# A four-stage "sandwich" on eight cores: the down step, the start of the scan and the attention sum of a hand-ordered kernel rearranged

## The chip, the cores and the metric

The kernel runs as one program on the eight cores of one Trainium2 chip. Every core executes the same instructions on its own inputs. The time of a run is that of the slowest core, in device microseconds (us). Engines are named as the profile does: PE (matrix products and transposes), PEld (PE's weight loads, which overlap products), DVE, ACT and POOL (operations on SBUF and PSUM), SP (issues the DMA transfers here). Results of PE land in PSUM, eight banks of 128 x 512 fp32.

## The reference

The input x is 4 x 1024 x 128 (batches, tokens, channels). Four stages follow each other, each wrapped the same way:

```python
x = x + layernorm(attention(layernorm(x)))   # L0 attention
x = x + layernorm(mixture0(layernorm(x)))    # L0 ffn
x = x + layernorm(ssm(layernorm(x)))         # L1 attention
x = x + layernorm(mixture1(layernorm(x)))    # L1 ffn

# attention: 16 heads of 8, causal and linear, running sums over tokens
q, k = elu(z @ Wq.T + bq) + 1, elu(z @ Wk.T + bk) + 1;  v = z @ Wv.T + bv
kv = cumsum(k[..., :, None] * v[..., None, :], tokens);  o = einsum(q, kv) @ Wo.T + bo
# mixture0: 16 experts of 64, top 2 by softmax scores, and a shared one of 128
h = (z @ W1_up) * silu(z @ W1_gate);  out = sum_e cw[:, e] * (h_e @ W2_e) + shared
# ssm: residual r (its input), rmsnorm, 256 inner channels, 16 states each
x = silu(causal_conv4(rms(r) @ in_w.T));  delta = softplus(x @ Wd1.T @ Wd2.T + b)
h_t = exp(delta_t * A) * h_(t-1) + delta_t * x_t * B_t;  y_t = h_t . C_t      # 1024 steps
out = r + ((y + x * W_D) * silu(rms(r) @ skip_w.T)) @ out_w.T
# mixture1: 8 experts of 341, top 2, silu(z @ w1) * (z @ w2) @ w3
```

## The kernel before, in words

**Who computes what.** A batch has 1024 tokens, eight tiles of 128, in two groups of four tiles (512 tokens). Core 2b + h owns half h of batch b. The attention and the first mixture run over both groups on each core, because the sums and the scan need the first half; a core's first half of tokens is group 0, its own half is group 1. In the SSM stage the first half's state is not scanned: since only its last state is needed, the sum over its tokens of delta x B times a power of the decay is formed (`power_product`, `gather`, with an `accum_out` into `entry`) for each of the N = 16 states. The own half is scanned by DVE (`scan_step`, two channel halves of 128 x 512 for each state, L1307). The last mixture runs over the own half alone. No core talks to another.

**The order of work.** Each engine runs its steps in the order of a table, `ORDER`, written out by hand for `act`, `dve`, `pe` and `pool` (L97 to L262); each step is a function that waits on semaphores and issues its instructions. No planner stands behind it, so a step that waits holds back all that follows on its engine.

**A mixture block.** `moe_block` (PE) makes two 128 x 512 products, gate and up, each as three fp32r products (L1432, L1433, L1436) of a high and a low part of both `z` and the weights. ACT takes the silu of the gate (L832), DVE multiplies it with up (`product`, L1211). The routing weight of a block's experts is spread over partitions by PE (`spread_row`, L1493) into the bank M_ROW, copied by ACT (`copy_row`, L815, `cwB`), and multiplied in by POOL (`weigh`, L633, `weighted`). ACT rounds the result (`high`, L823), DVE takes the difference (`low`, L1202), both into `a`, and `down` (PE) makes three fp32r products of `a` and the weights' parts, accumulated in M_SUM. The first mixture has 9 blocks for each of two groups (8 of them routed), the last one 22 blocks, all routed. Weights come in pieces of three blocks into `raw`, are rounded by ACT and their low parts taken by POOL (L695) or, after the first 9 blocks of the last mixture, by DVE.

**The scan's preparation.** After the first mixture DVE closes statistics, POOL forms scales (`scan_scales`, L575 to L587), DVE normalizes four tiles to `zs` (L1222), PE transposes them, the four taps of the convolution with `in_w` are eight fp32 products (`ssm_prep` part 3), ACT takes silu, small products make the inputs of delta, B and C, and delta is a softplus of ACT, DVE and POOL parts (parts 8 to 11). Meanwhile POOL multiplies `mpow` (ACT, L920) by `mdx` for each n (L664), PE spreads a row of B (L1599), and DVE gathers (L1292).

**The end of a stage.** `end` on DVE takes layer norm statistics of `ys`, centers it (L1018), POOL takes the deviation, DVE multiplies and adds to `X` and takes the next stage's statistics. Warming products (`warm`, L1356) multiply constants into an unused bank.

## Time and profile before

| | us |
|---|---|
| three runs, slowest core | 341.36, 335.85, 327.08; median 335.85 |
| profiled execution, its own time | 327.55 |
| its span, on the slowest core | 325.8 (the eight cores: 317.7 to 325.8) |
| busy in the span: PE, DVE, ACT, POOL | 253.0 (78%), 249.1 (76%), 185.4 (57%), 212.2 (65%) |
| PEld | 144.2 (44%) |

The page has the span in 40 slices of 8.1 us, each digit the busy tenths of one:

```profile
PE   3799988789966989049890669887889589999960
DVE  5278897979886879782767689999858657899844
ACT  1665326569464782437869547656513357877630
POOL 3579771475285433958894999899735837676742
```

Read it from left to right: attention fills six slices, the first mixture the next eight or nine, then slices 15 to 23 prepare the scan, DVE's row of nines is the scans, and PE's row of nines near the end is the last mixture.

### The profile page before, as it was taken

What the parts mean: (1) busy time and instruction counts of PE and PEld (TensorE: products, weight loads), DVE (VectorE), ACT (ScalarE), POOL (GpSimd) and SP (SyncE); (2) the same over time, 40 slices, a digit from 0 to 9 for tenths busy, and PEclk for the clock granted to TensorE, in tenths of its full rate; (3) what the DMA queues carried; (4) which work ended last, traced back from release to release, by engine and by line L of the source; (5) the groups of instructions that cost most, each with busy time, mean ns of one, the idle gap of its engine ahead of it and who ended that gap; (6) DMA issues with size and microseconds to landing.
All of it is one profiled execution on the core that took longest, in us unless ns stands there. A gap on an engine that the chain in (4) does not pass through costs nothing. (4 is left out here: it accounts for less than half of the span.)

```text
span 325.8 us, 3556 instructions; the slowest of 8 cores (317.7 to 325.8 us)
## 1 busy us (share of the span) xinstructions
PE 253.0 (78%) x901; PEld 144.2 (44%) x901; DVE 249.1 (76%) x518; ACT 185.4 (57%) x358; POOL 212.2 (65%) x173
## 2 busy tenths in 40 slices
PE   3799988789966989049890669887889589999960
PEld 1245545566644544023330224333335367777730
DVE  5278897979886879782767689999858657899844
ACT  1665326569464782437869547656513357877630
POOL 3579771475285433958894999899735837676742
PEclk9899998999998999759995658996999989999987
DMA  5940000000000000000000000000026112020001
GB/s 129 258 98 2 2 0 0 0 4 0 0 3 0 0 1 0 0 2 0 0 1 0 0 1 0 2 0 1 0 66 225 19 57 72 12 86 0 1 0 33
DMA packets 6458, 8.76 MB, mean 27 GB/s; under 512 B 2147, under 2 KB 5027, under 8 KB 6438
## 3 DMA queue, kind: packets, MB, share of 16 engines
q1 hardware_dynamic: 6438, 8.53, 9.4%
q8 instruction: 7, 0.11, 0.1%
q14 instruction: 13, 0.11, 0.1%
HBM read 8.27 MB, written 0.26 MB: 26 GB/s over the span
## 5 line engine op out<-in xcount | busy, mean ns | idle before, releaser
L633 POOL TENSOR_TENSOR weighted<-product,cwB 128x512 f32<-128x512 f32 x38 | 53.5, 1420 | 29.0 <-DVE a L1202 15.8
L664 POOL TENSOR_TENSOR mdB<-mpow,mdx 128x1024 f32<-128x1024 f32 x16 | 37.2, 2363 | 10.7 <-DVE mdx L1276 4.5
L1599 PE MATMUL PS<-mparts,pickr 128*128 128x512 f32 x48 | 25.0, 589 | 22.4 <-DVE mdB L1292 13.3
L1356 PE MATMUL PS<-onesb 128*128 128x512 bf16 x141 | 38.5, 431 | 4.9 <-DMA carry<-in_carry 4.9
L1307 DVE TENSOR_TENSOR_SCAN mh<-PS,entry,mdB 128x512 f32<-128x512 f32 x32 | 38.3, 1259 | 1.5 <-POOL mdB L676 1.4
L676 POOL TENSOR_TENSOR mdB<-mdx,ys 128x1024 f32<-128x1024 f32 x16 | 37.4, 2355 | 2.2 <-ACT ys L941 2.2
L1202 DVE TENSOR_TENSOR a<-weighted,a 128x512 fp32r<-128x512 f32 x40 | 31.3, 804 | 7.9 <-ACT a L823 7.5
L1432 PE MATMUL PS<-z,wsplit 128*128 128x512 f32 x80 | 35.7, 446 | 1.9 <-DVE product L1211 1.9
L1608 PE MATMUL PS<-mP,ident 128*128 128x512 f32 x64 | 31.7, 640 | 1.9 <-DVE mP L1316 1.9
L1436 PE MATMUL PS<-z,wsplit 128*128 128x512 f32 x80 | 32.4, 405 | 1.0 <-POOL z L618 1.0
L1433 PE MATMUL PS<-z,wsplit 128*128 128x512 f32 x80 | 32.1, 401 | 0.0
L1292 DVE SCALAR_TENSOR_TENSOR mdB<-PS,mdB 128x512 f32<-128x512 f32 x32 | 20.4, 686 | 14.4 <-PE PS L1599 9.6
L823 ACT ACTIVATE a<-weighted 128x512 fp32r<-128x512 f32 x40 | 24.6, 629 | 11.7 <-POOL weighted L633 10.5
L932 ACT ACTIVATE PS<-mdl,aneg 128x512 f32<-128x512 f32 x32 | 21.8, 691 | 16.1 <-DVE mh L1307 16.1
L1211 DVE TENSOR_TENSOR product<-PS,silu 128x512 f32<-128x512 f32 x40 | 26.2, 682 | 5.3 <-PE PS L1436 3.1
L832 ACT ACTIVATE silu<-PS 128x512 f32<-128x512 f32 x40 | 22.9, 593 | 8.3 <-PE PS L1436 6.7
L920 ACT ACTIVATE mpow<-mlate,aneg 128x512 f32<-128x512 f32 x32 | 20.6, 711 | 10.3 <-DVE mlate L1283 8.6
L1356 PEld LDWEIGHTS PS<-onesb 128*128 128x128 bf16 x141 | 14.9, 109 | 24.5 <-issue 7.7
L1599 PEld LDWEIGHTS PS<-mparts,pickr 128*128 128x128 f32 x48 | 9.8, 218 | 34.8 <-DVE mdB L1292 17.0
L695 POOL TENSOR_TENSOR wsplit<-raw,wsplit 128x384 fp32r<-128x384 f32 x18 | 17.7, 1003 | 9.5 <-ACT wsplit L784 9.5
L1432 PE MATMUL PS<-a,wsplit 128*128 128x512 f32 x40 | 18.6, 466 | 3.0 <-DVE a L1202 2.8
L1608 PEld LDWEIGHTS PS<-mP,ident 128*128 128x128 f32 x64 | 13.0, 206 | 17.2 <-issue 13.1
(190 smaller groups left out, 559.7 us busy)
## 6 DMA issues: line engine op xcount, KB each, us to landing
raw<-in_wm SPq DMA_DIRECT2D x10, 576.0 KB, 6.1
X<-in_x SPq DMA_DIRECT2D x2, 256.0 KB, 4.3
wtaps<-in_taps_wide SPq DMA_DIRECT2D x1, 512.0 KB, 4.5
out_x<-X SPq DMA_DIRECT2D x2, 128.0 KB, 1.9
wqkv<-in_wqkv SPq DMA_DIRECT2D x1, 192.0 KB, 3.7
raw<-in_wm SPq DMA_DIRECT2D x1, 192.0 KB, 2.3
wskip<-in_wskip SPq DMA_DIRECT2D x1, 128.0 KB, 5.5
win<-in_win SPq DMA_DIRECT2D x1, 128.0 KB, 5.1
```

The costliest lines, as they stand in the source:

```text
L633: pool.tensor_tensor(buf["weighted"][:, kk % 2, :], buf["product"][:, kk % PRODUCTS, :], w, ALU.mult)\
L664: pool.tensor_tensor(mdB[:, n % 3], mpow[:, n % DECAYS], mdx[:, 0], ALU.mult)\
L676: pool.tensor_tensor(mdB[:, kk % 3], mdx[:, 1], mBs[n % 2].rearrange("p (o t) -> p o t", o=1).to_broadcast([P, 2, GW]), ALU.mult).then_inc ...
L1202: dve.tensor_tensor(buf["a"][:, kk % 3, 1, :], buf["weighted"][:, kk % 2, :], buf["a"][:, kk % 3, 0, :].bitcast(F32), ALU.subtract).then_i ...
L1211: dve.tensor_tensor(buf["product"][:, kk % PRODUCTS, :], bank(M_UP[kk % 2]), buf["silu"][:, kk % 2, :], ALU.mult)\
L1307: dve.tensor_tensor_scan(mh[:, n % 3, h, :], bank(S_DEC[h]), mdB[:, kk % 3, h, :], entry[:, h, n:n + 1], ALU.mult, ALU.add).then_inc(MAM[" ...
L1356: mm(bank(k), onesb[:, :], onesb[:, :].rearrange("p (o t) -> p o t", o=1).to_broadcast([P, 4, P]), start=True, stop=True)
L1432: mm(dst, w[0], x[:, 0], start=start, stop=False)
L1433: mm(dst, w[1], x[:, 0], start=False, stop=False)
L1436: return mm(dst, w[0], x[:, 1], start=False, stop=stop)
L1599: return mm(bank(k), pickr[:, j:j + 1].to_broadcast([P, P]), mparts[:, g, :], start=True, stop=True)
L1608: r = mm(bank(S_SUM[h]), ident[:, :], mP[:, weighed_slot(n), h, :], start=False, stop=(n == ADDED[-1]))
```

## The change

It rewrites several steps and the order table with them.

- **Down step.** `weigh` moves from POOL to DVE, reads the row straight from its PSUM bank and writes over the product (`hidden`). `copy_row`, `high` and `low` are gone. `down` is one fp32 product of `hidden` and the unsplit weights in `raw`, so two weights of a block are split instead of three (256 wide), all low parts by POOL. A slot of `raw` is free only once its blocks were added, and loads for the last mixture start once the first one's blocks were added.
- **Epilogues.** Statistics are read from PSUM; centering goes from DVE to ACT as a bias (`mvn`), and so do the normalizations `zm` and `zs`. `scan_scales` has three POOL operations instead of eight.
- **Gathers.** For n = 0, 3, 6, 9 (`SUMMED`) ACT writes the power to PSUM, and DVE multiplies B's row with `mdx` (`weigh_row`); POOL forms the other twelve. The second half's delta no longer needs POOL.
- **Attention.** The first tile has its own load. Products of Q, K and V alternate between two banks. The addition of `ao` is part of an accumulation on PE. Nine and seven warming products run ahead of the wait for the identity.
- **Skip and output.** The skip projection moves behind most of the scans. The last state is weighed, added, gated and projected by halves. PE adds the residual to the output's banks with a product by the identity.

The core of the diff, without the order table. Loads and scales:

```diff
                 if c < SLOTS:
 
-                    sp.wait_ge(MAM["half_scanned"], 2 * N)
+                    sp.wait_ge(F[0]["block_added"], GROUPS * BLK0)
                 else:
-                    sp.wait_ge(*low_weights(1, PIECE * (c - SLOTS + 1) - 1))
+                    sp.wait_ge(F[1]["low_weights_ready"], PIECE * (c - SLOTS + 1))
+                    sp.wait_ge(F[1]["block_added"], PIECE * (c - SLOTS + 1))
...
-                n = 8 * g
-                pool.wait_ge(x_ready[SSM], g + 1)
-                pool.tensor_tensor(mt[:, 0], rs, rs, ALU.mult).then_inc(step, 1)
-                pool.tensor_tensor(mt[:, 1], mv[:, :, 0], mneg[:, :], ALU.mult).then_inc(step, 1)
+                step, n = MAM["scale_step"], 3 * g
+                out3 = [mr[:, i, GT * g:GT * g + GT] for i in range(2)]
+                pool.wait_ge(ep[MOE0], EP * (g + 1))
+                if due(g):
+                    pool.wait_ge(step, n)
+                pool.tensor_tensor(mt[:, :], group(MV[SSM], g)[:, :, 0], mneg[:, :], ALU.mult).then_inc(step, 1)
+                pool.wait_ge(MAM["scale_input"], g + 1)
+                pool.tensor_tensor(out3[0], vs[:, g], mhalf[:, :], ALU.pow).then_inc(step, 1)
                 pool.wait_ge(step, n + 2)
-                pool.tensor_tensor(mt[:, 2], mt[:, 0], mv[:, :, 1], ALU.mult).then_inc(step, 1)
-                pool.tensor_tensor(out3[2], mt[:, 1], rs, ALU.mult).then_inc(step, 1)
-                pool.wait_ge(step, n + 4)
-                pool.tensor_tensor(mt[:, 3], mt[:, 2], eps4[:, :], ALU.add).then_inc(step, 1)
-                pool.wait_ge(step, n + 5)
-                pool.tensor_tensor(mt[:, 4], mt[:, 3], mhalf[:, :], ALU.pow).then_inc(step, 1)
-                pool.wait_ge(step, n + 6)
-                pool.tensor_tensor(out3[0], mt[:, 4], rs, ALU.mult).then_inc(step, 1)
-                pool.wait_ge(step, n + 7)
```

Statistics' centering and `zs` on ACT:

```diff
-                act.activation(ys(ATTN, g), bank_tiles(7), ACT.Copy).then_inc(ys_ok[ATTN], 1)
+                act.wait_ge(ep[ATTN], EP * g + 3)
+                for t in range(GT):
+                    r = act.activation(ys(ATTN, g)[:, t, :], bank_tiles(7)[:, t, :], ACT.Identity,
+                                       bias=mvn[:, ATTN, GT * g + t:GT * g + t + 1])
...
             def ssm_prep(g, part):
+                if part == 0:
+                    act.wait_ge(MAM["scale_step"], 3 * (g + 1))
+                    if due(g):
+                        act.wait_ge(MAM["ln_transposed"], g)
+                    for t in range(GT):
+                        i = act_norm(zs[:, t, :], GT * g + t, 1, mr[:, 0, GT * g + t:GT * g + t + 1])
+                    i.then_inc(MAM["ln_ready"], 1)
```

Down step (DVE, then PE):

```diff
-                dve.tensor_tensor(buf["product"][:, kk % PRODUCTS, :], bank(M_UP[kk % 2]), buf["silu"][:, kk % 2, :], ALU.mult)\
+                if due(kk - HIDDEN + 1):
+                    dve.wait_ge(f["block_added"], kk - HIDDEN + 1)
+                dve.tensor_tensor(buf["hidden"][:, kk % HIDDEN, :], bank(M_UP[kk % 2]), buf["silu"][:, kk % 2, :], ALU.mult)\
                    .then_inc(f["product_ready"], 1)
 
+            def weigh(m, g, k):
+
+                f, kk, i = F[m], kth(m, g, k), nth((MOE0, MOE1)[m], g)
+                dve.wait_ge(f["product_ready"], kk + 1)
+                dve.wait_ge(f["row_ready"], ROWS[m] * i + sum(first <= k for first in FIRSTS[m]))
+                h = buf["hidden"][:, kk % HIDDEN, :]
+                dve.tensor_tensor(h, bank(M_ROW), h, ALU.mult).then_inc(f["weighted_ready"], 1)
...
             def down(m, g, k):
                 f, kk, B, i = F[m], kth(m, g, k), BLKS[m], nth((MOE0, MOE1)[m], g)
-                pe.wait_ge(f["low_ready"], kk + 1)
+                s, b = slot_of(k)
+                if k < len(HOLDS[m]):
+                    pe.wait_ge(f["weighted_ready"], routed_before(m, g, k) + 1)
+                else:
+                    pe.wait_ge(f["product_ready"], kk + 1)
...
-                split_product(bank(M_SUM), weights(k, 2), buf["a"][:, kk % 3], start=(k == 0), stop=(k == B - 1))\
+                mm(bank(M_SUM), raw[:, s, b, 2, :], buf["hidden"][:, kk % HIDDEN, :], start=(k == 0), stop=(k == B - 1))\
                     .then_inc(f["block_added"], 1)
```

Powers (ACT) and gathers (DVE):

```diff
+                    if n in SUMMED:
+                        if n == SUMMED[0]:
+                            act.wait_ge(F[0]["product_ready"], GROUPS * BLK0)
+                        else:
+                            act.wait_ge(MAM["half_gathered"], 2 * SUMMED[SUMMED.index(n) - 1] + 2)
+                        power_to = bank(S_POWER[h])
...
 
-                dve.wait_ge(MAM["powers_weighed"], n + 1)
-                dve.wait_ge(MAM["b_spread"], n + 1)
+                if n in SUMMED:
+                    dve.wait_ge(MAM["row_weighed"], SUMMED.index(n) + 1)
+                else:
+                    dve.wait_ge(MAM["powers_weighed"], PRODUCTS.index(n) + 1)
+                    dve.wait_ge(MAM["b_spread"], n + 1)
                 for h in range(2):
-                    dve.scalar_tensor_tensor(mdB[:, n % 3, h, :], bank(S_B[n % 2]), 1.0, mdB[:, n % 3, h, :],
+                    if n in SUMMED:
+                        dve.wait_ge(MAM["power_ready"], 2 * n + h + 1)
+                    dve.scalar_tensor_tensor(mdB[:, n % 3, h, :],
+                                             bank(S_POWER[h] if n in SUMMED else S_B[n % 2]), 1.0, mdB[:, n % 3, h, :],
                                              ALU.mult, ALU.mult, accum_out=entry[:, h, n:n + 1])\
                        .then_inc(MAM["half_gathered"], 1)
+
+            def weigh_row(n):
+
+                dve.wait_ge(MAM["delta_x_ready"], 2)
+                dve.wait_ge(MAM["b_spread"], n + 1)
+                if n >= 3:
+                    dve.wait_ge(MAM["half_gathered"], 2 * (n - 2))
+                dve.tensor_tensor(mdB[:, n % 3],
+                                  bank(S_B[n % 2]).rearrange("p (o t) -> p o t", o=1).to_broadcast([P, 2, GW]),
+                                  mdx[:, 0], ALU.mult).then_inc(MAM["row_weighed"], 1)
```

Output, gate and residual:

```diff
-            def gate(u):
-                at = columns(SSM, u)
-                dve.wait_ge(MAM["state_added"], N)
+                for hs in ((0, 1), (1, 2)) if n == N - 1 else ((0, 2),):
+                    c = bank(S_C[n % 2]).rearrange("p (o t) -> p o t", o=1)
+                    dve.tensor_tensor(mP[:, weighed_slot(n), hs[0]:hs[1]], mh[:, n % 3, hs[0]:hs[1]],
+                                      c.to_broadcast([P, hs[1] - hs[0], GW]), ALU.mult).then_inc(MAM["dve_c_ready"], 1)
+
+            def gate(h):
+                dve.wait_ge(MAM["state_added"], N + h)
                 dve.wait_ge(MAM["skip_silu_ready"], 2)
-                dve.tensor_tensor(myg[:, :, at], PS[:, 6:8, at], myg[:, :, at], ALU.mult).then_inc(MAM["gated_ready"], 1)
...
+            def ssm_out(h):
+                pe.wait_ge(MAM["gated_ready"], h + 1)
+                for u in range(UNITS):
+                    n = [t % GT for t in tiles(SSM, u)]
+                    for t in n:
                         r = mm(PS[:, S_PREP[1][u], t * P:t * P + P], myg[:, h, t * P:t * P + P], wout[:, h, :],
-                               start=(h == 0), stop=(h == 1))
-                r.then_inc(MAM["out_proj_ready"], 1)
-
...
+            def add_residual(u):
+                n = [t % GT for t in tiles(SSM, u)]
+                pe.wait_ge(MAM["residual_ready"], 1)
+                pe.wait_ge(MAM["half_scanned"], 2 * N)
+                mm(PS[:, S_PREP[1][u], columns(SSM, u)], ident[:, :],
+                   ys(SSM, 1)[:, n[0]:n[-1] + 1, :].rearrange("p t d -> p (t d)"), start=True, stop=False)
+
```

Attention's sum on PE:

```diff
             def transpose_output(i):
-                pe.wait_ge(ATT["o_ready"], i + 1)
-                pe.wait_ge(ATT["lnT_copied"], min(i + 4, TILES))
+
+                q, o = i % 2, bank(6, P)
                 if due(i):
                     pe.wait_ge(ATT["oT_copied"], i)
-                pe.transpose(bank(0, P), ao[:, i % 2, :], ident[:, :]).then_inc(ATT["o_transposed"], 1)
-
...
-                if due(i):
                     pe.wait_ge(ATT["qT_copied"], i + 1)
                     pe.wait_ge(ATT["state_masked"], i)
-                    pe.wait_ge(ATT["o_ready"], i)
-                    r = mm(bank(6, P), aqT[:, q, :], asm[:, :], start=True, stop=True)
-                if i == TILES - 1:
-                    r.then_inc(ATT["state_added"], 1)
-                else:
-                    pe.wait_ge(ATT["v_copied"], i + 1)
-                    pe.wait_ge(ATT["feature_ready"], i + 1)
-                    mm(bank(5, P), aphi[:, q, P:2 * P], av[:, q, :], start=(i == 0), stop=True,
-                       skip_group_check=True).then_inc(ATT["state_added"], 1)
+                    mm(o, asm[:, q, :], aqT[:, q, :], start=True, stop=False)
+                pe.wait_ge(ATT["o_ready"], i + 1)
+                mm(o, ao[:, q, :], ident[:, :], start=(i == 0), stop=True).then_inc(ATT["o_transposed"], 1)
```

Three places in the order of instructions follow. The first is **PE in the last mixture**, at its first rows of the routing weights and first down step. Before, a row (`cwT` by `pickmb`) is followed by the three products of a down step, then by the blocks (`z` by `wsplit`):

```order
L1493 MATMUL PS<-cwT,pickmb 128x512
L1432 MATMUL PS<-a,wsplit 128x512
L1433 MATMUL PS<-a,wsplit 128x512
L1436 MATMUL PS<-a,wsplit 128x512
L1432 MATMUL PS<-z,wsplit 128x512
L1433 MATMUL PS<-z,wsplit 128x512
L1436 MATMUL PS<-z,wsplit 128x512
```

With the change:

```order
L1532 MATMUL PS<-hidden,raw 128x512 x2
L1516 MATMUL PS<-cwT,pickmb 128x512
L1454 MATMUL PS<-z,wsplit 128x512
L1455 MATMUL PS<-z,wsplit 128x512
L1458 MATMUL PS<-z,wsplit 128x512
L1454 MATMUL PS<-z,wsplit 128x512
```

A down step is one fp32 product, and no row or block stands between its first two.

The second is **DVE in the scan's preparation**, from the first half's delta on (`mdx`, `mlate`), before:

```order
L1273 SCALAR_TENSOR_TENSOR mdx<-mdl,carry,mxs 128x512 x2
L1283 SCALAR_TENSOR_TENSOR mlate<-one,mdl 128x512 x2
L1222 TENSOR_SCALAR zs<-X,mr 128x128 x4
L1292 SCALAR_TENSOR_TENSOR mdB,entry<-PS,mdB 128x512 x18
L1240 TENSOR_TENSOR mparts<-PS,mparts 32x512
L1292 SCALAR_TENSOR_TENSOR mdB,entry<-PS,mdB 128x512 x4
L1247 TENSOR_SCALAR mxb<-PS,bd2 128x512 x2
L1253 TENSOR_SCALAR mw<-mab 128x1024
L1261 TENSOR_TENSOR mxb<-mxb,mw 128x1024
L1267 TENSOR_TENSOR mdl<-mxb,mlog 128x512 x2
L1276 TENSOR_TENSOR mdx<-mdl,mxs 128x512 x2
L1292 SCALAR_TENSOR_TENSOR mdB,entry<-PS,mdB 128x512 x10
```

With the change:

```order
L1288 SCALAR_TENSOR_TENSOR mdx<-mdl,carry,mxs 128x512 x2
L1298 SCALAR_TENSOR_TENSOR mlate<-one,mdl 128x512 x2
L1323 TENSOR_TENSOR mdB<-PS,mdx 128x1024
L1312 SCALAR_TENSOR_TENSOR mdB,entry<-PS,mdB 128x512 x6
L1323 TENSOR_TENSOR mdB<-PS,mdx 128x1024
L1312 SCALAR_TENSOR_TENSOR mdB,entry<-PS,mdB 128x512 x6
L1323 TENSOR_TENSOR mdB<-PS,mdx 128x1024
L1312 SCALAR_TENSOR_TENSOR mdB,entry<-PS,mdB 128x512 x4
L1242 TENSOR_TENSOR mparts<-PS,mparts 32x512
L1312 SCALAR_TENSOR_TENSOR mdB,entry<-PS,mdB 128x512 x2
L1323 TENSOR_TENSOR mdB<-PS,mdx 128x1024
L1312 SCALAR_TENSOR_TENSOR mdB,entry<-PS,mdB 128x512 x6
```

The four `zs` are gone from DVE, and multiplications of B's row (L1323) stand among the gathers (L1312; L1292 before).

The third is **POOL ahead of its power products**. `vx` and RS2 belong to the statistics of the SSM stage, `mt` and `mr` are the scales. Before:

```order
L551 TENSOR_TENSOR vx<-MV2,eps4 128x4
L553 TENSOR_TENSOR RS2<-vx,mhalf 128x4
L575 TENSOR_TENSOR mt<-RS2 128x4
L576 TENSOR_TENSOR mt<-MV2,mneg 128x4
L578 TENSOR_TENSOR mt<-mt,MV2 128x4
L579 TENSOR_TENSOR mr<-mt,RS2 128x4
L581 TENSOR_TENSOR mt<-mt,eps4 128x4
L583 TENSOR_TENSOR mt<-mt,mhalf 128x4
L585 TENSOR_TENSOR mr<-mt,RS2 128x4
L587 TENSOR_TENSOR mr<-mt,mr 128x4
L664 TENSOR_TENSOR mdB<-mpow,mdx 128x1024 x13
L653 TENSOR_TENSOR mxb<-mxb,mab 128x1024
```

With the change:

```order
L564 TENSOR_TENSOR mr<-mt,mr 128x4
L535 TENSOR_TENSOR vx<-mvy,eps4 128x4
L537 TENSOR_TENSOR rsy<-vx,mhalf 128x4
L560 TENSOR_TENSOR mt<-MV2,mneg 128x4
L562 TENSOR_TENSOR mr<-vs,mhalf 128x4
L564 TENSOR_TENSOR mr<-mt,mr 128x4
L535 TENSOR_TENSOR vx<-MV2,eps4 128x4
L537 TENSOR_TENSOR RS2<-vx,mhalf 128x4
L571 TENSOR_TENSOR mr<-mt,RS2 128x4
L623 TENSOR_TENSOR mxn<-mxn,carry 128x3
L633 TENSOR_TENSOR mdB<-mpow,mdx 128x1024 x12
```

The scales of the second half stand ahead of RS2, in three operations, and the twelve products stand in one piece, without `mxb`.

## Rows read from the trace of the kernel before

**Rows 1.** Engine time by stretch: us; busy and instructions per engine; clock, DMA, GB/s.
```profile
0.00:52.10 52.10, 42.39 (x151) 21.64 (x151) 36.02 (x94) 23.17 (x70) 34.39 (x39) 0.93 0.32 76
52.10:120.00 67.90, 57.31 (x236) 37.30 (x234) 55.27 (x143) 46.23 (x89) 33.90 (x39) 0.97 0.00 1
120.00:189.10 69.10, 41.58 (x135) 18.79 (x136) 47.85 (x113) 41.02 (x62) 49.79 (x31) 0.80 0.00 0
189.10:239.60 50.50, 42.51 (x95) 19.16 (x95) 49.29 (x42) 29.80 (x49) 44.16 (x19) 0.84 0.00 0
239.60:260.40 20.80, 15.49 (x72) 8.19 (x72) 12.55 (x39) 5.56 (x13) 14.05 (x18) 0.99 0.39 119
260.40:310.70 50.30, 49.03 (x203) 36.46 (x203) 40.91 (x71) 36.54 (x71) 31.74 (x23) 0.97 0.11 38
310.70:325.80 15.10, 4.67 (x14) 2.68 (x13) 7.21 (x19) 3.04 (x7) 4.15 (x6) 0.74 0.06 18
```

**Rows 2.** PE in order of time, last mixture: start, us, engine, line, operation.
```profile
280.61 0.39 PE L1436 MATMUL PS<-z,wsplit 128*128 128x512 f32 x1
280.84 0.40 PE L1432 MATMUL PS<-z,wsplit 128*128 128x512 f32 x1
```

**Rows 3.** PE in order of time, attention: two fp32 products and what follows.
```profile
37.76 1.88 PE L1367 MATMUL PS<-akv,tri 128*128 128x512 f32 x4
39.48 1.67 PE L1356 MATMUL PS<-onesb 128*128 128x512 bf16 x7
```

**Rows 4.** Groups by line and form: busy us, mean ns, idle before, releaser.
```profile
L633 POOL TENSOR_TENSOR weighted<-product,cwB 128x512 f32<-128x512 f32 x38 | 53.5, 1420 | 29.0 <-DVE a L1202 15.8 <-issue 8.3 <-ACT cwB L815 4.6
...
L664 POOL TENSOR_TENSOR mdB<-mpow,mdx 128x1024 f32<-128x1024 f32 x16 | 37.2, 2363 | 10.7 <-DVE mdx L1276 4.5 <-ACT mpow L920 3.6 <-DVE mdB L1292 2.6
...
L1202 DVE TENSOR_TENSOR a<-weighted,a 128x512 fp32r<-128x512 f32 x40 | 31.3, 804 | 7.9 <-ACT a L823 7.5
L1211 DVE TENSOR_TENSOR product<-PS,silu 128x512 f32<-128x512 f32 x40 | 26.2, 682 | 5.3 <-PE PS L1436 3.1 <-ACT silu L832 2.2
...
L1292 DVE SCALAR_TENSOR_TENSOR mdB<-PS,mdB 128x512 f32<-128x512 f32 x32 | 20.4, 686 | 14.4 <-PE PS L1599 9.6 <-POOL mdB L664 4.7
...
L695 POOL TENSOR_TENSOR wsplit<-raw,wsplit 128x384 fp32r<-128x384 f32 x18 | 17.7, 1003 | 9.5 <-ACT wsplit L784 9.5
...
L1316 DVE TENSOR_TENSOR mP<-mh,PS 128x1024 f32<-128x1024 f32 x11 | 13.0, 1206 | 1.2 <-issue 1.1
...
L1018 DVE TENSOR_SCALAR ys<-ys,mvy 128x128 f32<-128x128 f32 x24 | 6.2, 311 | 0.3
...
L1183 DVE TENSOR_SCALAR zm<-X,MV,RS 128x128 f32<-128x128 f32 x12 | 4.3, 415 | 0.8 <-POOL RS L553 0.8
...
L653 POOL TENSOR_TENSOR mxb<-mxb,mab 128x1024 f32<-128x1024 f32 x1 | 2.8, 2789 | 0.0
...
L1091 DVE TENSOR_TENSOR ao<-PS,ared 128x128 f32<-128x128 f32 x7 | 2.0, 291 | 0.2
...
L850 ACT ACTIVATE ys<-X,mr,RS 128x128 f32<-128x128 f32 x4 | 1.6, 478 | 0.0
```

**Rows 5.** DVE in order of time, from the first mixture's end to the output.
```profile
128.45 0.38 DVE L999 BATCH_NORM_AGGREGATE MV<-bnx 128x2 f32<-128x6 f32 x4
...
135.68 7.19 DVE L1222 TENSOR_SCALAR zs<-X,mr 128x128 f32<-128x128 f32 x4 [2.10 <-POOL mr L587]
...
189.07 1.28 DVE L1307 TENSOR_TENSOR_SCAN mh<-PS,entry,mdB 128x512 f32<-128x512 f32 x1 [1.44 <-POOL mdB L676]
...
247.10 0.49 DVE L1009 BATCH_NORM_STATS2 bny<-ys 128x6 f32<-128x128 f32 x2
```

**Rows 6.** POOL in order of time: its first power products.
```profile
135.59 6.94 POOL L664 TENSOR_TENSOR mdB<-mpow,mdx 128x1024 f32<-128x1024 f32 x3
```

**Rows 7.** PE in order of time: the transposes ahead of the second convolution.
```profile
142.93 1.11 PE L1427 MATMUL PS<-ident,zs 128*128 128x128 f32 x4 [12.51 <-DVE zs L1222]
```

**Rows 8.** DMA issues of the page: KB each, median us to landing.
```profile
raw<-in_wm SPq DMA_DIRECT2D x10, 576.0 KB, 6.1
```

739 lines of the change are left out of this document (376 added, 363 removed), and 22 rows, old and new, of the table ORDER.

## The prediction, as it was made

> **What bounds the kernel now.** I read the table of engine time by stretch first, cut at the kernel's own joints: attention (to 52.1 us), the first mixture (to 120.0), the preparation of the scan (to 189.1), the scans (to 239.6), their output up to the last mixture's first block (to 260.4), that mixture (to 310.7) and the tail [rows 1]. In each, the reader should look for the engine that is nearly full. In the last mixture it is PE: 49.03 of 50.3 us. In the scans it is DVE: 49.29 of 50.5. In the first mixture PE has 57.31 of 67.9, no engine is full, and hand-offs cost the rest. In the preparation **none** is: PE 41.58, DVE 47.85, POOL 49.79 of 69.1. That is a chain, and chains can be cut. So I then read that stretch in order of time: DVE closes the statistics of the first mixture's result at 128.45 + 0.38 = 128.83 [rows 5], POOL does eight tiny operations until its first product at 135.59 [rows 6], DVE spends 7.19 us on four normalizations `zs` [rows 5], and only at 142.93 can PE transpose them [rows 7]. From 135.59 on POOL forms 16 power products of 2363 ns, and `mxb` in 2.79 us on top [rows 4].
>
> **Attention and start.** The change frees DVE of seven additions `ao` (7 x 0.29 = 2.0), of centering (0.311 each, 4 here, overlapping; I take 0.9) and of `zm` (4 here; 4.3/12 x 4 = 1.4) [rows 4]. That is 4.3 us ahead of the first block. ACT takes over four activations of about 0.48 for each set of four tiles (L850) [rows 4]; its load here is 23.17 of 52.1 [rows 1], which hides them. If it did not, they would cost what they save. The first tile now comes by a transfer of its own and its shift needs no other tile, and the products of Q, K, V alternate between two banks. No row shows a one-tile load; I bound it by 0 and by 4, and take 2. Since PE, DVE and POOL are all below 83% here, part of the 4.3 turns into idle time; together **-6** (0 to -9). What is late next is POOL's `akv`, one per tile.
>
> **First mixture and last mixture: the down step.** Each block's down product was three fp32r matmuls with starts 0.23 apart [rows 2], 0.70 us; it becomes one fp32 product of two records. The nearest rows: two such products (4 records, 37.76) are over when the next matmul starts at 39.48, so 0.86 each [rows 3]. I take 0.86; the ends are 0.70, if the fp32 form were no dearer than three passes, and 0.94, four starts of [rows 2]. PE thus pays 0.16 x 40 = **+6.4 us**, 2.9 in the first mixture's 18 blocks and 3.5 in the last one's 22. By the Trainium skill (FP8 and Floating Point Precision, TensorE Precision Notes) true fp32 takes four passes through the array, a rule that speaks for the upper end: 3.2 us more over 40 blocks.
>
> Against it stands the shorter chain behind a product: POOL's weighing (1420 ns), ACT's high part, DVE's low part (804) become one DVE multiplication from PSUM, which I price at the 656 ns of `product` (26.2/40) [rows 4]. ACT also stops copying rows. DVE's load per block is unchanged within 0.2 us, minus 13 splits that go to POOL, which is free of all weighing. First mixture: idle PE time is 67.9 - 57.31 = 10.6 us; I let the shorter chain take back 4.4 of it, so 2.9 - 4.4 = **-1.5** (+4 to -6). Last mixture: PE is full, so +3.5; its tail held PE idle for 10 of 15.1 us [rows 1], with POOL, ACT, DVE in series for the last blocks. The chain loses about 1.3 + 0.6 = 1.9 and a centering, and four downs instead of six are left: -3.5. Net **0** (-2 to +5). The down step now reads `raw` itself, so a slot's transfer starts only after its last down; a 576 KB piece lands in 6.1 us at the median [rows 8], and three to four blocks of 2.3 us lie between: hidden, but only just.
>
> **Preparation of the scan.** Two chains. (a) The statistics: centering no longer stands ahead (-0.8), POOL does one power and one product instead of eight steps (6.8 to about 1.5), ACT normalizes in 4 x 0.478 = 1.9 instead of DVE's 7.19. Transposes start at 120.0 + 8.0 + 3.7 = 131.7, not 142.9, **-11** on this chain. (b) That gain is only collected if POOL's queue ends earlier. Four of the 16 products (n = 0, 3, 6, 9) go to DVE as row x delta, one operation from PSUM of 1024 columns, price 1206 ns (L1316) [rows 4], and `mxb` leaves POOL. POOL's work falls from 16 x 2.36 + 2.8 = 40.6 to 12 x 2.36 = 28.4. Walking the two queues: DVE's gathers n = 0, 1 run early, then wait for the convolution (8 fp32 products of 0.86, 6.9, ahead of row 2 in PE's queue) until about 20.7 us after the mixture's end; from there POOL is the slower one, with each product waiting for the gather two before it, and its 12th ends at 46, the first input product at 48.4. The delta of the second half comes at 48.2, since its queue position is behind gather 14. I put the first scan at 52 after the mixture's end, where it was 69.1 (189.07) [rows 1, 5]: **-17** (-10 to -22). DVE's own sum there, 32 gathers (20.4), 4 x 1.2, 7.8 for the delta of the second half (12 operations of 512 columns at about 0.65) and 11 before its first row, is 44 of 52, so it does not bind. The skip projection (two fp32 products on PE, its silu and two table loads on ACT) leaves this stretch; the 37 warming matmuls stay.
>
> **Scans.** The counts are equal: 32 scans, 11 products on DVE, 16 + 5 on POOL, 32 additions on PE. PE gains the skip (2 x 0.86) and two residual matmuls of half the columns (0.9), and loses six warming ones; it stood at 42.51 of 50.5. POOL gets splits, 256 wide instead of 384, at the end. **0** (-2 to +4).
>
> **From the last scan to the first block.** 20.8 us [rows 1]. The last state by halves lets the gate of half 0 run while half 1 is added, and the output product starts with half 0; statistics come straight from PSUM, without the addition of the residual, which PE has put in before. First statistics were at 247.10, 7.5 after 239.6 [rows 5]; I get 2 x 0.66 for the last product's halves, 0.86 for the addition of half 1, 0.66 for its gate, 0.45 for half of a 512-column output product, and 1 for five hand-offs, an estimate: 4.3 to 4.6, so -3. Two centerings and `zm` leave DVE (-1.3). Weights are loaded and split during the scans, so POOL's low part `z` is not behind two splits of 1.0 (L695) [rows 4] (-1.2): **-5.5** (-3 to -7). Cover: if POOL's eight splits of some 0.7 are not done, 2 come back. The table load for the skip's silu runs beside the last scan; uncovered, it would put the gate back by its length.
>
> **Sum.** -6 - 1.5 - 17 + 0 - 5.5 + 0 = -30 against the profiled execution: 327.55 - 30 = 297.6, a span of 295.8. The median of the three runs, 335.85, is 8.3 above that execution, the lowest, 327.08, beside it; for the median after I add about 1.5 and say **299 us**.
>
> **The rivals.**
> A. Only half of the preparation's gain comes: the order of ACT, which carries 32 powers, the exponentials and now the normalizations and both PSUM copies for delta, makes POOL wait; -8 instead of -17, and the first mixture gives back PE's 2.9 unhidden: 299 + 9 + 4.4 = 312. For it: DVE waits there already by PE's rows and by POOL. Against: two table loads and the skip leave ACT. 0.16.
> B. **Slower.** The weights' row is no longer copied, so one bank passes between PE (row) and DVE (weigh) for each of 38 routed blocks, in PE's queue, with blocks behind it. If PE stood still for row 0.39 + weigh 0.66 + two hand-offs, 1.2 us, in each, that is +46, so 345. It ends above the present time only if more than 30/38 = 0.8 us per block is exposed. The order against it: between a row and the next lie a block or downs of 0.9 to 2.3 us. 0.04.
> C. The start and the mixtures yield their upper bounds: -9, -6, -22 make 285 to 289. 0.05.
> D. The forecast, 0.65, with its own range 289 to 306.
> E. The forecast, but a down product costs 0.94, as four starts of 0.235 would: +3.2, so 302, inside D's range. For it: the fp32 form gives PE two records of which each may hold two passes. Against: the rows' 0.86. 0.10. The Trainium skill's four passes (same page and section) are this case.
>
> By these, range **288 to 314**: it leaves out half of C, B, and A's upper part. A measurement of this kernel tells about 2% from no change, 6.7 us, so faster means below 329.2 against the median, 321 against the profiled execution: D, E, C and nearly all of A: **0.92**; within 2% **0.04**; slower **0.04**.
>
> **What will show it.** In the changed kernel's stretches: PE's transposes of `zs` within 12 us of the last down step; the first scan 50 to 54 after it; a down product of 0.86 between starts; the last mixture at 50 us or a little more with PE full; statistics under 5 us behind the last scan. It is wrong if the first scan is more than 60 us behind the mixture, if PE's rows wait for DVE's `hidden` by more than 10 us in all, or if PE waits for `raw`.

## The result, and the profile after

| | before | changed |
|---|---|---|
| runs, us | median 335.85 (327.08 to 341.36) | median **295.92** (295.76 to 296.74) |
| ratio | 1 | **0.907**, 95% interval 0.902 to 0.911 |
| profiled execution / its span | 327.55 / 325.8 | 295.76 / 293.7 |

The ratio compares runs in the faster state alone, 296.7 with 327.2 us, and so leaves out those of the kernel before at 336 to 341. The forecast was 299 with a range of 288 to 314, so the number is in it. The sum behind it is not right, though: two of its terms were far off and one was missing, and they cancelled. The page of the changed kernel, on its slowest core: span, busy time by engine, then, in tenths for 40 slices, PE, POOL and the granted clock.

```profile
span 293.7 us, 3233 instructions; the slowest of 8 cores (279.9 to 293.7 us)
...
PE 255.7 (87%) x825; PEld 140.0 (48%) x825; DVE 212.9 (73%) x471; ACT 158.8 (54%) x334; POOL 145.1 (49%) x135
...
PE   7899899999999996936626899899999999999990
...
POOL 3689570141110045869779998999441002213002
PEclk9999999999999999865555788888888888888897
```

PE now has 87% of the span, with nines throughout the first mixture (slices 7 to 14), where 7 and 6 stood among them, and POOL, free of the weighing, is nearly idle there. But PEclk, the granted clock of PE, falls to 5 in the preparation of the scan and then reads 8 almost to the end, where the kernel before read mostly 9. The list of cores (span, mean granted clock) says whose that is:

```profile
core 0: 293.7 us, clock 0.852
core 1: 293.5 us, clock 0.852
core 2: 280.3 us, clock 0.935
core 3: 286.1 us, clock 0.915
core 4: 279.9 us, clock 0.919
```

Cores 0 and 1 are over 13 us longer than cores 2 and 4, with the same instructions. The stretches of core 4 follow, cut at its first block, last down step, first scan, last scan, first block of the last mixture and its last down step. ([rows 1] has the last two of these joints at 260.4 and 310.7, but the first block and the last down step stand at 258.7 and 316.8 there.)

```profile
0.00:43.60 43.60, 39.23 (x165) 22.01 (x165) 32.97 (x82) 25.97 (x91) 31.41 (x43) 1.00 0.35 91
43.60:99.60 56.00, 55.31 (x213) 33.07 (x210) 45.90 (x131) 31.31 (x58) 8.84 (x14) 1.00 0.00 1
99.60:152.30 52.70, 33.99 (x91) 14.36 (x90) 41.70 (x110) 41.57 (x73) 36.85 (x22) 0.74 0.09 34
152.30:202.00 49.70, 42.33 (x94) 19.13 (x94) 49.40 (x42) 33.63 (x57) 48.96 (x25) 0.86 0.00 0
202.00:217.70 15.70, 15.08 (x74) 8.43 (x73) 7.54 (x30) 4.20 (x12) 8.35 (x16) 1.00 0.01 2
217.70:271.80 54.10, 53.40 (x194) 33.62 (x193) 32.41 (x65) 20.31 (x39) 9.49 (x14) 1.00 0.15 48
271.80:279.90 8.10, 0.74 (x5) 0.40 (x4) 2.96 (x14) 1.91 (x6) 1.79 (x4) 0.72 0.11 32
```

Against the same core of the kernel before, whose stretches last 51.4, 67.0, 68.6, 49.2, 19.7, 58.2 and 8.9 us, read from its timeline in the same way, the seven differences are -7.8, **-11.0**, -15.9, +0.5, -4.0, -4.1 and -0.8: -43 us, not -30. Cores differ by some us in these stretches; the differences of the eight cores' medians stand in the table of the prediction's steps. In the second row PE is busy for 55.31 of 56.00 us; in [rows 1] it was 57.31 of 67.90. On core 0 of the changed kernel the output and the last mixture take longer, 19.4 and 61.5 us, at a granted clock of 0.81 and 0.82:

```profile
204.50:223.90 19.40, 19.31 (x78) 10.62 (x76) 7.53 (x30) 4.34 (x13) 9.21 (x17) 0.81 0.00 1
223.90:285.40 61.50, 61.21 (x193) 39.04 (x193) 32.39 (x65) 20.41 (x39) 9.30 (x14) 0.82 0.14 42
```

### The profile page after: what moved, and what is told of

It reads as the page before. It is cut to its first block, busy times and chain, and to the rows that moved or that the text cites. A ratio compares the mean times of both kernels' runs of the same rounds, so it can differ in the third digit from the quotient of the medians.

```text
span 293.7 us, 3233 instructions; the slowest of 8 cores (279.9 to 293.7 us)
## 1 busy us (share of the span) xinstructions
PE 255.7 (87%) x825; PEld 140.0 (48%) x825; DVE 212.9 (73%) x471; ACT 158.8 (54%) x334; POOL 145.1 (49%) x135
## 4 chain that ended last, share of the span: by engine, by line
PE 63%; ACT 13%; DVE 9%; issue 6%; POOL 6%; DMA 1%; SPq 0%; POOLq 0%; DVEq 0%; ACTq 0%
PE PS L1532 13%; PE PS L1641 7%; PE PS L1454 7%; PE PS L1455 6%; PE PS L1458 6%; ACT mpow L927 4%; PE PS L1391 4%; PE PS L1380 3%; DVE mh L1338 3%; PE PS L1516 3%; PE PS L1631 2%; POOL mdB L633 1%; ACT PS L927 1%; ACT L688 1%; PE PS L1449 1%
## 5 line engine op out<-in xcount | busy, mean ns | idle before, releaser
L1631 PE MATMUL PS<-mparts,pickr 128*128 128x512 f32 x48 | 27.8, 648 | 20.2 <-DVE mdB L1312 14.8
L664 POOL TENSOR_TENSOR wsplit<-raw,wsplit 128x256 fp32r<-128x256 f32 x31 | 21.8, 730 | 43.6 <-ACT wsplit L758 43.6
L1532 PE MATMUL PS<-hidden,raw 128*128 128x512 f32 x80 | 42.1, 644 | 0.0
L1454 PE MATMUL PS<-z,wsplit 128*128 128x512 f32 x80 | 40.2, 502 | 0.3 <-ACT silu L800 0.3
L1224 DVE TENSOR_TENSOR hidden<-PS,hidden 128x512 f32<-128x512 f32 x38 | 25.7, 686 | 17.7 <-PE PS L1516 17.6
L1215 DVE TENSOR_TENSOR hidden<-PS,silu 128x512 f32<-128x512 f32 x40 | 27.3, 684 | 15.1 <-PE PS L1458 10.6
L1455 PE MATMUL PS<-z,wsplit 128*128 128x512 f32 x80 | 33.3, 416 | 0.0
L1458 PE MATMUL PS<-z,wsplit 128*128 128x512 f32 x80 | 33.2, 415 | 0.0
L633 POOL TENSOR_TENSOR mdB<-mpow,mdx 128x1024 f32<-128x1024 f32 x12 | 28.1, 2360 | 8.8 <-ACT mpow L927 7.2
L1631 PEld LDWEIGHTS PS<-mparts,pickr 128*128 128x128 f32 x48 | 11.1, 244 | 36.4 <-DVE mdB L1312 19.1
L1312 DVE SCALAR_TENSOR_TENSOR mdB<-PS,mdB 128x512 f32<-128x512 f32 x32 | 20.5, 687 | 9.1 <-POOL mdB L633 5.1
L1380 PE MATMUL PS<-onesb 128*128 128x512 bf16 x93 | 24.8, 427 | 1.6 <-DVE bias L1056 1.6
L1532 PEld LDWEIGHTS PS<-hidden,raw 128*128 128x128 f32 x80 | 16.1, 206 | 12.6 <-issue 8.4
L1641 PEld LDWEIGHTS PS<-mP,ident 128*128 128x128 f32 x60 | 13.6, 228 | 16.6 <-issue 15.2
L1454 PEld LDWEIGHTS PS<-z,wsplit 128*128 128x128 f32 x80 | 16.5, 206 | 8.2 <-issue 4.5
L1455 PEld LDWEIGHTS PS<-z,wsplit 128*128 128x128 f32 x80 | 16.5, 206 | 4.6 <-issue 1.9
```

Of the source, the lines that this page charges most:

```text
L633: pool.tensor_tensor(mdB[:, n % 3], mpow[:, j % DECAYS], mdx[:, 0], ALU.mult)\
L1215: dve.tensor_tensor(buf["hidden"][:, kk % HIDDEN, :], bank(M_UP[kk % 2]), buf["silu"][:, kk % 2, :], ALU.mult)\
L1224: dve.tensor_tensor(h, bank(M_ROW), h, ALU.mult).then_inc(f["weighted_ready"], 1)
L1380: mm(bank(k), onesb[:, :], onesb[:, :].rearrange("p (o t) -> p o t", o=1).to_broadcast([P, 4, P]), start=True, stop=True)
L1454: mm(dst, w[0], x[:, 0], start=start, stop=False)
L1455: mm(dst, w[1], x[:, 0], start=False, stop=False)
```

## What the low clock is

Cores 0 and 2 sit on one die and go through the preparation alike, at half clock with PE half idle. From 166 us on one has 0.81 and the other 1.00. First core 0, then core 2:

```profile
128.00:158.00 30.00, 14.72 (x21) 5.88 (x22) 25.69 (x59) 25.90 (x48) 24.95 (x11) 0.51 0.00 1
166.00:204.00 38.00, 35.12 (x74) 15.89 (x75) 37.31 (x33) 23.84 (x39) 35.99 (x17) 0.81 0.00 0
```

```profile
128.00:158.00 30.00, 15.74 (x22) 6.53 (x23) 25.69 (x58) 25.09 (x47) 25.98 (x12) 0.50 0.00 1
166.00:204.00 38.00, 32.64 (x81) 14.89 (x82) 37.58 (x33) 23.71 (x38) 37.78 (x22) 1.00 0.00 0
```

The down steps show that this level is real work lost. On core 4 three of them (six records, start 230.61) are over when the next product starts at 233.19, 0.86 us each; on core 0 they take from 237.87 to 241.02, **1.05 each**:

```profile
230.38 0.39 PE L1516 MATMUL PS<-cwT,pickmb 96*128 96x512 bf16 x1
230.61 2.74 PE L1532 MATMUL PS<-hidden,raw 128*128 128x512 f32 x6
233.19 0.38 PE L1516 MATMUL PS<-cwT,mixed 96*128 96x512 bf16 x1
```

```profile
237.60 0.45 PE L1516 MATMUL PS<-cwT,pickmb 96*128 96x512 bf16 x1
237.87 3.32 PE L1532 MATMUL PS<-hidden,raw 128*128 128x512 f32 x6
241.02 0.44 PE L1516 MATMUL PS<-cwT,mixed 96*128 96x512 bf16 x1
```

A clock of 0.81 is neither of the two levels (1.2 and 2.4 GHz) that the rows show elsewhere: fp32r products start 0.264 us apart on core 0 (224.23, 224.49, 224.75, ...), against 0.234 in [rows 2] and 0.43 at half clock. The Trainium skill (TensorE: Matmul & The Clock Gate, Seeing it yourself) describes such a level: a peak-current limiter takes a whole die to 13/16 of its clock once a third core of the die runs dense products. The level agrees with the row, 0.81; the scope does not, since cores 0 and 1 had it here and core 2 of the same die had 1.00. (Core 3, at 286.1 us, did not have it either; it is late because its first block stands at 48.3 us, and not at 43.6 to 45.5 as on the others.) In the seven runs of the changed kernel it was always pairs, by the mean clocks of the cores: cores 6 and 7; 0 to 5; 0 and 1; all; all but 4 and 5; 0, 1, 6, 7; all. Whichever pair had it set the time, which is why all runs agree at 296. To see whether it belongs to the kernel, I ran the changed kernel again, unaltered.

> The changed kernel once more, unaltered. Theory K: the spread between its cores (279.9 to 293.7 us) comes from one thing only, a granted clock of 0.81 from about 160 us on that some pairs of cores have and others have not; then the slowest core is again within 1 us of 294 with a mean clock of 0.85, the pairs without it stand at 280 to 283 with 0.92, and which pairs have it changes from run to run. Rival: it belongs to certain cores or to the data of a batch; then cores 0 and 1 have it again, in every run. If a run of the kernel before has its own pairs at such a level, its runs of 336 and 341 us beside 327 are explained too; if not, they stay open.

Measured, later: **286.4 us**, ratio to the kernel before 0.8745 (0.871 to 0.878), and no core with the low level:

```profile
core 0: 281.1 us, clock 0.935
...
core 7: 283.7 us, clock 0.920
```

So the expectation of 294 missed, and the part of theory K that could be seen held: without the level all cores stand at 281 to 284. The later runs are from two chips; which one the first runs were on is not known, so chip, time and chance are not told apart. The kernel before has it too. Among its runs beside this one, at 326.4 to 327.8, one took 337.3 us, with clocks of 0.833 to 0.844 on cores 4 to 7 and spans of 328 to 335. The runs of 341 and 336 us in the result were of this size, but their cores' clocks were not recorded. In the later runs a mean clock that low showed in 8 of 50 of the changed kernel and its variants (a ninth had 0.873 to 0.887 on four cores) and in 1 of 21 of the kernel before. What makes a chip grant less to a pair is not settled. Without the level the slowest cores are 41 us apart (286.4 against 327.5). In the first runs the low clock took back some 12: cores 0 and 4 are 13.8 us apart, 1.5 of which stand ahead of the first block (45.1 against 43.6). The stretches quoted below are all of cores without that level.

## Experiments on the down step and the first mixture

The prediction took back 4.4 of the first mixture's 10.6 us of idle PE time; the change took back nearly all. The waits of PE there, before on core 0 and then changed on core 4 (total us, times, longest):

```profile
PE PS L1493 <- ACT cwB L815: 2.5, 4, 0.7
PE PS L1427 <- DVE zs L1222: 2.0, 1, 2.0
PE PS L1432 <- DVE product L1211: 1.9, 3, 1.3
...
PE PS L1432 <- DVE a L1202: 0.3, 1, 0.3
```

```profile
PE PS L1516 <- ACT cwT L792: 0.7, 1, 0.7
```

The first of these lists was there before the forecast, and its last line speaks against it: for the low part `a`, the end of the chain behind a product, PE waited 0.3 us in all. The rest of its 10.2 us is spread over row copies, `product`, `zs` and `zm`, and transposed outputs. On core 4, which had no wait for `zs`, another part of the loss is the clock:

```profile
51.40:118.40 67.00, 58.46 (x236) 38.56 (x234) 54.53 (x145) 45.89 (x89) 33.53 (x39) 0.95 0.00 1
```

From 90 to 94 us PE was busy for 1.5 of 4 us there, and from 94 to 100 it had half clock; twelve fp32r products in it start 0.43 us apart instead of 0.234, an estimate of 2.3 us. The eight cores of the kernel before have 0.95 or 0.97 in this stretch, those of the changed kernel 1.00. In these traces the stretch with fewer waits also keeps its clock, and that part of the 11 us is not itself a wait.

**Is it the shorter chain behind a product?** The kernel before, with the fp32 down step and the longer hold of `raw` that it needs:

> The kernel before with one thing changed: the down step is one fp32 product of POOL's weighted tile and the unsplit weights, without ACT's high and DVE's low part (the row copy on ACT, the weighing on POOL, three split weights and everything else stay; four splits of the last mixture stand later in ACT's order since the raw weights are held longer). Theory H: what made the first mixture 12 us shorter is the chain behind a product, of which this cuts 0.63 + 0.80 us of three steps; then its first mixture goes from 68 to 60 to 65 us in spite of 2.9 us more work on PE, and the last one does not gain, being full of PE work (+1 to +4). Rival: the gain came from POOL's weighing of 1.42 us leaving the path, or from ACT's row copies and the new order; then the first mixture stays at 67 to 71 us and the whole kernel is 3 to 6 us slower than before.

```diff
-split_product(bank(M_SUM), weights(k, 2), buf["a"][:, kk % 3], ...)   # and steps high, low
+mm(bank(M_SUM), raw[:, s, b, 2, :], buf["weighted"][:, kk % 4, :], ...)   # four slots instead of two
+sp.wait_ge(F[1]["block_added"], PIECE * (c - SLOTS + 1))             # loads of the last mixture
```

Measured: 351.2 us, ratio **1.072** (1.066 to 1.077), slower. Its two mixtures, on core 7:

```profile
52.20:121.40 69.20, 60.31 (x219) 35.54 (x218) 46.98 (x130) 37.84 (x72) 31.15 (x39) 0.95 0.00 1
257.90:339.60 81.70, 65.01 (x193) 40.40 (x193) 25.86 (x56) 27.20 (x52) 32.34 (x26) 0.83 0.10 32
```

The first mixture takes 69.2 us, though high and low are gone; the median of eight cores is 67.8, where it was 66.3. The price of 2.9 for PE is met by some 1.5 of gain, and theory H fell, as the 0.3 us above would have it. The last mixture takes 81.7 instead of 58.1 (medians 79.8 and 58.3), because a slot of `raw` now stays occupied until its down steps, which this order has far behind their blocks. ACT waits for the weights:

```profile
ACT wsplit L784 <- DMA raw<-in_wm: 27.9, 5, 7.0
```

That is the "hidden, but only just" of the prediction, with the cover gone: 22 to 24 us, the lower clock of 0.83 that came with it included.

**Is it the row's way through ACT and POOL?** The changed kernel with that part undone in the first mixture, first the copy alone, then POOL's weighing too:

> The changed kernel with one thing undone in the first mixture: ACT copies the routing row to SBUF again (16 copies), PE's next row waits for that copy, and DVE weighs from the copy. The last mixture is as changed. Theory R: the 10 us of idle PE time that the change took away lay in these copies and what they hold (PE waited 2.5 us for them in the first mixture of the kernel before, and they stand in ACT's queue between the silus); then the first mixture takes 58 to 61 us instead of 56.1, the whole 2 to 5 us more. Rival, theory W: it was POOL's weighing (1.42 us each) with its hand-off that kept the products late; then this kernel stays within 1.5 us of the changed one. It also tests the slower rival of the prediction: if the single row bank held PE up, copying it away would be faster.

> As the kernel with row copies, and POOL does the 16 weighings of the first mixture from the copy, in place. Theory W: first mixture at 60 to 66 us, whole time 4 to 10 us above the changed kernel's. Theory R, or a third, theory O (neither: the new order of PE's queue, with downs later behind their products, and zm and centering gone from DVE, would have filled PE anyway): under 2 us more than the kernel with row copies.

```diff
+act.activation(buf["cwB"][:, j % 2, :], bank(M_ROW), ACT.Copy)        # 16 times; PE's next row waits for it
-dve.tensor_tensor(h, bank(M_ROW), h, ALU.mult)
+dve.tensor_tensor(h, buf["cwB"][:, k % 2, :], h, ALU.mult)            # a_pool_weigh: pool.tensor_tensor
```

Measured: 301.2 and 302.3 us, ratios 0.920 (0.916 to 0.923) and 0.922 (0.919 to 0.925), so some 15 and 16 us above 286.4. The first mixture takes 66.1 (core 0) and 69.9 us (core 4), the preparation behind it 56.1 and 55.6. With POOL's weighing the whole is only 1.1 us longer than with the copies alone, so theory W, that the weighing was what held the products, fell; on cores whose clock stayed at 1.00 the first mixture takes 68.3 us with it and 66.1 without. With the copy alone DVE stands still for the rows:

```profile
DVE hidden L1089 <- ACT cwB L657: 12.3, 10, 3.6
```

More than theory R asked for (2 to 5), so its size needed the reverse test: the kernel before, with DVE weighing from the bank and the copies gone.

> The kernel before with one thing changed in the first mixture: DVE weighs straight from the routing row's bank (a multiplication right behind the product where the row is there), ACT's 16 row copies and POOL's 18 weighings are gone; high and low parts, three fp32r products of the down step, the last mixture and all else stay. Theory R (the copies of the row through ACT's queue and the weighing behind them held PE up, not the high and low parts): the first mixture goes from 68 to 57 to 63 us and the kernel is 5 to 11 us faster than before. Rival, theory S (the loss of 12.7 us with row copies came only from putting copies into an order of steps that was not made for them): the first mixture stays within 3 us of 68.

```diff
-('row', 0, g, j) on ACT, ('weigh', 0, g, k) on POOL
+('weigh', 0, g, k) on DVE: dve.tensor_tensor(weighted, product, bank(M_ROW), ALU.mult)
```

Measured: 342.8 us, ratio 1.044 (1.034 to 1.053), but three of its five runs had the low clock on a pair. The two others took 337.0 and 339.1, against 327.2: about **3%** slower. Its first mixture takes 80.5 us on core 4, at a clock of 0.87 (median of the cores 79.0). PE waits for the weighing before it may spread the next row:

```profile
PE PS L1347 <- DVE weighted L1054: 13.3, 6, 4.4
```

Theory R fell as well. S asked for a first mixture within 3 us of 68 and missed too, but what it says of the order stands: this form as well loses in an order made for another. It is not the hand-off alone, as DVE now weighs and still forms the low parts. This wait is the ping-pong on one bank of the prediction's rival B: 13.3 us in six stops. In the changed kernel it is nothing, because its PE queue puts a block or down steps between two rows and DVE's queue weighs in time. Each form of the hand-off costs 1 to 15 us of the first mixture in an order that was not made for it. The 11 us belong to form, order and clock together, and no run here divides them; a row copy in an order of its own was not tried. Two smaller parts are seen below: `zs` and the scales of the first group.

## Experiments on the preparation of the scan

The chain that the prediction cut, on core 4: DVE's last statistics, ACT's `zs`, PE's transposes, the first scan.

```profile
106.12 0.38 DVE L1006 BATCH_NORM_AGGREGATE MV<-bnx 128x2 f32<-128x6 f32 x4
```

```profile
108.67 1.65 ACT L829 ACTIVATE zs<-X,mr 128x128 f32<-128x128 f32 x4 [3.39 <-POOL mr L564]
```

```profile
110.38 0.65 PE L1449 MATMUL PS<-ident,zs 128*128 128x128 f32 x4 [1.42 <-ACT zs L829]
```

```profile
152.35 2.46 DVE L1338 TENSOR_TENSOR_SCAN mh<-PS,entry,mdB 128x512 f32<-128x512 f32 x2 [1.26 <-POOL mdB L645]
```

From statistics to `zs` it is 2.2 us, where it was 6.8 [rows 5, 6]; `zs` takes 1.65 where it took 7.19 [rows 5]. The transposes stand 10.8 us behind the last down step (99.6), the first scan 52.7. Five parts were undone or added one at a time.

> The changed kernel with all 16 power products on POOL again, none as row times delta on DVE. If POOL's queue sets the start of the scans, as the prediction's step (b) has it, the first scan comes up to 4 x 2.36 = 9.4 us later, less what POOL now idles between its products (8.8 us in all, 7.2 of it behind ACT's powers): +2 to +9 us, with the scans' start some 55 to 62 us behind the first mixture instead of 52.7. Rival: ACT, which is busy for 41.6 of the 52.7 us and has the powers, the normalization and delta in one queue, is the one that binds; then the time changes by less than 2 us.

```diff
-SUMMED = (0, 3, 6, 9)
+SUMMED = ()
```

Measured: 289.0 us, 0.885 (0.880 to 0.890). The preparation takes 55.9 us (core 0), **+3.2** for four products of 2.36. POOL's waits for ACT's powers fall from 7.2 to 2.8 us, so part of the added work fills them: both queues, POOL's and ACT's, bind in turn.

> The changed kernel with the eight normalizations zs on DVE again, the second group behind the suffix scans, as before. If the chain statistics, scales, zs, transposes, convolution, delta of the second half sets the start of the scans (step (a)), the transposes come 3 to 6 us later and the whole time grows by 3 to 5 us. Rival: the gathers' queue alone sets it, since delta of the second half was computed at about 48 us with gathers waiting around it; then under 1.5 us.

```diff
-act_norm(zs[:, t, :], ...)
+dve.tensor_scalar(zs[:, t, :], X[:, i, :], mr[:, 0, i:i + 1], mr[:, 1, i:i + 1], ALU.mult, ALU.add)
```

Measured: 289.1 us, 0.883 (0.880 to 0.887): preparation +2.0, and +1.4 in the first mixture, where the first group's `zs` stands.

> The changed kernel with the deviation and the eight scale operations on POOL ahead of zs, as before, instead of three. They stand on the chain statistics, scales, zs, transposes: PE would transpose 3.5 to 5 us later, and if the first part of the preparation is a chain, the scans start 2 to 5 us later. Rival: ACT's powers fill the time until the convolution's result, and delta of the second half has slack; then less than 1 us.

```diff
-scan_scales: mt, pow(vs), mr
+x_deviation, then the eight operations of the kernel before
```

Measured: 293.2 us, 0.896 (0.894 to 0.898), +6.8 on the slowest core and +9.3 on core 4 (290.5 against 281.2), the dearest small part. ACT waits 6.00 and 7.41 us for the scales ahead of the two groups' `zs` (3.4 in the changed kernel):

```profile
85.34 1.65 ACT L835 ACTIVATE zs<-X,mr 128x128 f32<-128x128 f32 x4 [6.00 <-POOL mr L574]
...
118.79 1.65 ACT L835 ACTIVATE zs<-X,mr 128x128 f32<-128x128 f32 x4 [7.41 <-POOL mr L574]
```

```profile
44.80:105.00 60.20, 57.02 (x212) 34.06 (x210) 45.92 (x131) 31.23 (x58) 10.93 (x21) 0.97 0.00 1
105.00:162.60 57.60, 35.16 (x90) 15.41 (x90) 41.78 (x111) 41.86 (x73) 38.43 (x26) 0.73 0.10 31
```

The second group's wait grows by 4.0 us and the preparation with it, by 4.9; another 4.2 (60.2 against 56.0) are the first group's, whose transposes are in PE's queue ahead of the mixture's blocks. Of these, 2.6 are the wait (6.00 against 3.43), as on the three cores that kept a clock of 1.00 there and took 58.6; the rest came with a clock of 0.97. A step that I had priced once is paid twice.

> The changed kernel with the skip projection in the preparation of the scan again (two fp32 products on PE ahead of the second small projection, two silus on ACT behind those of x, no table load of its own). ACT has no idle time between 114 and 149 us in the changed kernel's trace, so if ACT's queue binds the preparation, its 1.2 us and PE's 1.7 us or more (at half clock up to 3.5) delay the start of the scans by 1.2 to 4 us, and the end by as much; the scans lose two table loads on ACT, which cost nothing there. Rival: POOL's products and DVE's gathers bind, and the skip is free here: within 1 us.

```diff
-PE, ACT: ('skip',) behind add 11 and decay 15
+PE: ('skip',) ahead of ('sprep', 1, 5); ACT: behind ('sprep', 1, 4)
```

Measured: 290.5 us, or 289.3 without one run that had the low clock on a pair, 0.885 (0.880 to 0.891): preparation 55.5 on core 4, +2.8, but 54.0 on three of the eight cores. So four undone parts cost 3.2, 2.0, 4.9 and up to 2.8 there, 12.9 for the 15.9 gained. They need not add up, as each was undone alone. The expectations for the row products and the skip held; `zs` came to +2.7 in the whole where 3 to 5 was expected, and the scales to more, as both groups paid for them.

> A version that could beat the changed kernel: a fifth gather (n = 12) as row times delta on DVE, so POOL forms 11 products, and ACT's residual normalization (1.65 us) and one weight copy (0.4 us) moved behind the start of the scans. If ACT and POOL together bind the preparation, its 52.7 us shrink by 1.5 to 3 us and the end comes as much earlier. Rival: DVE's own gathers with delta of the second half bind by now, or the fifth row delays them by its 1.2 us; then within 1 us of the changed kernel, or slower.

```diff
-SUMMED = (0, 3, 6, 9)
+SUMMED = (0, 3, 6, 9, 12)          # and ACT's residual and split 1 behind the first decays, PE's first rows of C two steps later
```

Measured: 288.2 us, 0.881 (0.878 to 0.884): no better than the changed kernel, and its preparation is longer, 54.4 on core 4. By the code a power for a PSUM bank waits for the gather that empties it, and ACT's later powers stand behind it. POOL waits 11.1 us for powers instead of 7.2 (this kernel, then the changed one):

```profile
POOL mdB L633 <- ACT mpow L927: 11.1, 5, 3.7
```

```profile
POOL mdB L633 <- ACT mpow L927: 7.2, 4, 3.4
```

No version of these runs beats the changed kernel.

## Experiments on the start and the warming products

> The changed kernel with its first four tiles in one load and one set of statistics, as before, instead of one tile and three. The prediction took 2 us for the first tile's own load, with ends 0 and 4. If the chain load, statistics, shift, first product runs through it, the first block comes 1.5 to 3 us later and so does the end. Rival: constants and weights of the projections land later than the first tile, so that its early arrival is not used; then under 0.7 us.

```diff
-LOADS = (range(0, 1), range(1, GT), range(GT, TILES))
+LOADS = (range(0, GT), range(GT, TILES))
```

Measured: 286.7 to 298.1 us; three of its four runs had the low clock in some pairs, so it has no ratio. The first block can be read in spite of that, as it stands ahead of any such stretch: the median of eight cores is 47.0 us, against 44.9 in the unaltered run (44.1 to 45.1 in the profiles of the other kernels with that load): **2.1 us** for the first tile's own load, predicted 2.

> The changed kernel without the 37 warming products behind the first mixture and without the 34 ahead of the last one. They use no engine that anybody waits for. If the granted clock is held up by PE's activity, the second convolution (7.1 us at the full clock) takes up to twice as long and delays the start of the scans by up to 7 us, and the last mixture starts its first blocks at half clock: +5 to +12 us in all. Rival: the clock behind a gap of 10 us is the same without them, then under 1 us. If in addition the level of 0.81 shows in fewer cores than in other kernels, PE's idle and busy swings are its cause; if none of this chip's runs has it anyway, nothing follows on that.

```diff
-('warm', 2, 7, 2), ('warm', 3, 7, 2), ('warm', 32, 7, 2)
-('warm', 1, 4, 3), ('warm', 11, 4, 3), ('warm', 18, 4, 3), ('warm', 2, 4, 3), ('warm', 2, 4, 3)
```

Measured: 289.4 us, 0.882 (0.878 to 0.886). On core 0 the preparation is unchanged at 52.7 us, and the output and the last mixture take 16.3 and 55.3 instead of 15.7 and 54.1, with a clock of 0.96 there. So the 34 before the last mixture are worth about 1.8 us, and the 37 behind the first one next to nothing: the preparation has a mean clock of 0.67 without them and 0.76 with them, and the median of the cores is 52.9 against 52.7 us. The expectation of 5 to 12 missed, as did its rival's under 1; 1.2 of the 3.0 us are in neither stretch and stay open.

The other parts of the change had no run of their own: attention's sum and the two banks for Q, K and V, the last state by halves, the residual on PE. What they are worth is read from the stretches alone.

## The prediction, step by step

| step | predicted | core 4 (medians of eight cores) | |
|---|---|---|---|
| attention and start | -6 (0 to -9) | -7.8 (-6.7) | right; the load's 2 us measured at 2.1 |
| first mixture | -1.5 (+4 to -6) | -11.0 (-10.3) | **wrong, outside its bounds** |
| scan preparation | -17 (-10 to -22) | -15.9 (-16.6) | right |
| scans | 0 (-2 to +4) | +0.5 (+0.5) | right |
| last scan to first block | -5.5 (-3 to -7) | -4.0 (-3.0) | at the small end of its bounds |
| last mixture and tail | 0 (-2 to +5) | -4.9 (-4.7) | **wrong side, outside** |
| low clock | no term | 0; some +12 to the slowest core | **missing** |

**The first mixture.** The step that failed is "I let the shorter chain take back 4.4 of it". Both the mechanism and the size were wrong: PE waited 0.3 us for that chain, and cutting high and low alone gained some 1.5 us against PE's 2.9 in the order before. The idle time of PE was a sum of small waits in an order of steps, and in the new order nearly all of it is gone. A better bound was at hand: 10.6 us of idle time less the 2.9 for the down step is -7.7, where I stopped at -6. Even that is not the floor. The changed stretch takes 56.0 us, less than PE's busy time of 57.31 before, since that time held products at half clock.

**The last mixture.** "PE is full, so +3.5" was read from a window cut at 260.4 and 310.7. From the first block at 258.7 to the last down step at 316.8 PE had 53.4 of 58.1 us at a clock of 0.95, so there were some 5 us to win at its ends: PE waited 2.5 for `a`, 1.1 for the weights and 1.0 for `z`, and had a clock of 0.85 in the first 11.3 us. Here the shorter chain did count. The sign given for it, 50 us or a little more, missed with the window: it is 54.1. The down step itself cost what was said, 0.86, and not the 0.94 of rival E. That price took each of four passes at the 0.234 of an fp32r product. The warming products of 512 columns start closer:

```profile
100.81 8.15 PE L1380 MATMUL PS<-onesb 128*128 128x512 bf16 x37
```

With 0.38 for the last one, as single bf16 products of this size last above, the other 36 intervals are 0.216 us each, and four of them make 0.86. By the Trainium skill (FP8 and Floating Point Precision, TensorE Precision Notes) true fp32 takes four passes; the trace does not speak against that count, only against 0.94 as its price. The cover of the raw weights held in the new order, and cost 24 us in the old one.

**Preparation.** Both chains were right in the main, with transposes 10.8 us (said 11.7) and the first scan 52.7 us (said 52) behind the mixture. Inside, POOL's twelfth product ends at 49.0 (said 46) and the second half's delta at 50.3 (said 48.2); POOL waits 1.4 us for that delta ahead of its first input product, so at the end it is delta that is late and not POOL's queue. That POOL alone would bind was too simple: four products of 2.36 more cost 3.2, not 9.4, since POOL was already waiting 7 us for ACT's powers. Rival A named that queue.

**From the last scan on.** Gates and statistics of core 4:

```profile
204.77 0.69 DVE L1355 TENSOR_TENSOR myg<-PS,myg 128x512 f32<-128x512 f32 x1 [1.39 <-PE PS L1646]
205.63 0.69 DVE L1355 TENSOR_TENSOR myg<-PS,myg 128x512 f32<-128x512 f32 x1 [0.17 <-PE PS L1646]
207.40 0.49 DVE L1025 BATCH_NORM_STATS2 bny<-PS 128x6 f32<-128x128 f32 x2 [1.08 <-PE PS L1678]
```

The last scan ends at 202.0, so the statistics come 5.4 us later. The prediction said 4.6 at most, and under 5 as its sign, after 7.5 before: the term was 0.8 us too good.

**Rivals.** B did not occur, though its mechanism is real: 13.3 us of it in the order before. C has the time that is measured without the low clock, 286.4 in 285 to 289, but not by its terms: the preparation gave -15.9 and not its -22, the first mixture -11.0 and not -6, and the last one -4.9. I gave it 0.05, and the range of 288 to 314 would have missed 286.4. So the forecast met its number by luck: 295.9 came out near 299 because 13 us of unforeseen gain met some 12 us of unforeseen clock.

## What to carry to other kernels

With queues in a fixed order, a cheaper hand-off is worth nothing by itself: two parts of this change, each put alone into the kernel before, made it 3 and 7% slower, and undoing one of them in the changed kernel cost 5%. List what the engine that will bind a stretch waits for before a term is given to any of it, and cut the stretch at its first and last instruction. Let the range reach at least to that engine's busy time, which can shrink too where it holds work at half clock. Count a small step once for every place where it is issued, and look at each core's clock before a time is explained.

## What the hardware showed

Two things I had not expected. The granted clock can stay near 0.81 for 120 us (166 to 285 us) on a pair of cores, with products 0.264 us apart instead of 0.234, while another core of the same die has 1.00. It cost a core some 12 us, was there in each of the first seven runs of the changed kernel and in few of the later ones. And half clock for some 30 us in the preparation (0.50 and 0.51 above) costs little, as PE was busy for half of that time only, unless it falls on a step of the chain: in the unaltered repetition core 1 had a clock of 0.61 and then 0.82 where its second convolution stands, which took 8.7 us instead of core 0's 7.1, and its preparation 53.5 instead of 52.7.
